# SyncE's first loads ahead of the block of engine programs, and its wait for the store behind the block's closing barrier

## The chip, the cores and the metric

The kernel runs on one core of a Trainium2 chip. The metric is the device time of one execution in microseconds (us); less is better. Engines: TensorE (PE), VectorE (DVE), ScalarE (ACT), GpSimd (POOL), SyncE (SP).

## What is computed

A factorization-machine term over binary features. `x0` is 1024 x 12500 of 0 or 1 (int32), `W` is 12500 x 16 (f32), the output has 1024 numbers.

```python
m = (x0 > 0).astype(W.dtype)
s = m @ W
q = m @ jnp.sum(W * W, axis=-1)
return 0.5 * (jnp.sum(s * s, axis=-1) - q)
```

## The kernel before, in words

The 12500 features are laid out as 97 chunks of 128 rows and a small rest of two partial chunks. For each chunk VectorE makes a bf16 mask (x > 0), and TensorE multiplies it, for 8 tiles of 128 batch rows, with 51 columns: the 16 factors and one column with minus half of the sum of squares, each in three bf16 parts (`wq_parts`). All products accumulate in PSUM (`acc`). At the end VectorE adds the three parts (`sums`), squares and sums (`y`), and y is stored.

The work is written by hand as one program for each engine inside `nc.Block()`; semaphores order them. Entering the block is a branch on each engine that has a program in it; leaving it is a branch to the block's end, where all five engines meet at a barrier.
- SyncE (lines 118 to 127) loads the weights, the rest and 12 chunks as `x_plain` in two loads (line 123), waits for the last closing step of VectorE (`close_done`), stores y (line 126) and waits for the store (line 127, recorded under line 69).
- GpSimd waits for the first of these loads and then issues the others: four of 14 chunks into the two buffers `x_half` (line 144), one of 8 chunks (line 134), five for the trunk of the last 21 chunks (`x_trunk`, line 152) and four for their last batch tile (`x_last`, line 158). The later ones wait until masks have freed a buffer.
- VectorE prepares `wq_parts` from the first load (lines 174 to 193), then makes masks for two chunks at a time (line 196), and closes (lines 246 to 269).
- TensorE follows the masks (line 276).
- ScalarE has no program in the block.

Of the kernel before, what the change touches and what calls it, by code (L numbers as in the profile page):

```python
# [7 lines left out]
ALU = mybir.AluOpType  # L8
AX_X = mybir.AxisListType.X
# [4 lines left out]
P = 128  # L14
BATCH = 1024
TILES = BATCH // P
PARTS = 3
# [39 lines left out]
def build(nc: bass.Bass, x: bass.AP, out: bass.AP):  # L57
# [11 lines left out]
    with ExitStack() as ctx:  # L69
# [46 lines left out]
        block = ctx.enter_context(nc.Block())  # L116

        @block.sync
        def _(sp):
            a, end = W_AT, X_AT  # L120
            for n, k in enumerate(PLAIN_LOADS):
                end += k * BATCH
                sp.dma_start(x_plain[:, a:end], x[:, a:end]).then_inc(plain_loaded[n], 16)
                a = end
            sp.wait_ge(close_done, CLOSE_STEPS)
            sp.dma_start(out, y[:, :]).then_inc(out_stored, 16)
            sp.wait_ge(out_stored, 16)

        @block.gpsimd
        def _(pool):  # L130
            def load_block(n):
                h, c, k = BLOCKS[n]
                at = X_AT + block_start(n) * BATCH
                pool.dma_start(x_half[h][:, c * BATCH:(c + k) * BATCH],  # L134
                             x[:, at:at + k * BATCH]).then_inc(block_loaded[n], 16)

            pool.wait_ge(plain_loaded[0], 16)
            for b in range(2 * TURNS):
                if b >= 2:  # L140

                    pool.wait_ge(mask_ready, PLAIN_PAIRS + (b - 1) * HALF_PAIRS)
                at = X_AT + (PLAIN + b * HALF) * BATCH
                pool.dma_start(x_half[b % 2][:, :], x[:, at:at + HALF * BATCH]).then_inc(half_loaded[b % 2], 16)  # L144

            pool.wait_ge(mask_ready, PLAIN_PAIRS + (2 * TURNS - 1) * HALF_PAIRS)
            load_block(0)
            c = 0
            for n, k in enumerate(TRUNK_LOADS):  # L150
                at = X_AT + MAIN * BATCH + c * TRUNK
                pool.dma_start(x_trunk[:, c * TRUNK:(c + k) * TRUNK],  # L152
                               x[:, at:at + k * TRUNK]).then_inc(trunk_loaded[n], 16)
                c += k
            c = 0
            for n, k in enumerate(LAST_LOADS):
                at = X_AT + MAIN * BATCH + TAIL * TRUNK + c * P
                pool.dma_start(x_last[:, c * P:(c + k) * P], x[:, at:at + k * P]).then_inc(last_loaded[n], 16)  # L158
                c += k

        @block.vector
        def _(dve):

            def w_part(t):
                return wq_parts[:, :, t, 0:FACTORS]

            def q_part(t):
                return wq_parts[:, :, t, FACTORS]

            w = x_plain[:, W_AT:LEFT_AT].bitcast(F32).rearrange("p (c f) -> p c f", f=FACTORS)  # L170

            dve.wait_ge(plain_loaded[0], 16)
            nc.vector.tensor_copy(w_part(0), w).then_inc(prep_done, 1)  # L174
            nc.vector.tensor_tensor(w_sq[:, :, :], w, w, ALU.mult).then_inc(prep_done, 1)  # L175
            dve.wait_ge(prep_done, 1)
            nc.vector.tensor_tensor(w_rest[:, :, :], w, w_part(0), ALU.subtract).then_inc(prep_done, 1)  # L177
            dve.wait_ge(prep_done, 3)
            nc.vector.tensor_copy(w_part(1), w_rest[:, :, :]).then_inc(prep_done, 1)  # L179
            dve.wait_ge(prep_done, 4)  # L180
            nc.vector.tensor_tensor(w_part(2), w_rest[:, :, :], w_part(1), ALU.subtract).then_inc(prep_done, 1)  # L181

            nc.vector.tensor_reduce(q[:, :], w_sq[:, :, :], AX_X, ALU.add).then_inc(prep_done, 1)  # L183
            dve.wait_ge(prep_done, 6)
            nc.vector.tensor_scalar(q_half[:, :], q[:, :], -0.5, None, ALU.mult).then_inc(prep_done, 1)
            dve.wait_ge(prep_done, 7)
            nc.vector.tensor_copy(q_part(0), q_half[:, :]).then_inc(prep_done, 1)
            dve.wait_ge(prep_done, 8)
            nc.vector.tensor_tensor(q_rest[:, :], q_half[:, :], q_part(0), ALU.subtract).then_inc(prep_done, 1)
            dve.wait_ge(prep_done, 9)  # L190
            nc.vector.tensor_copy(q_part(1), q_rest[:, :]).then_inc(prep_done, 1)
            dve.wait_ge(prep_done, 10)
            nc.vector.tensor_tensor(q_part(2), q_rest[:, :], q_part(1), ALU.subtract).then_inc(prep_done, 1)  # L193

            def make_mask(dst, src):
                return nc.vector.tensor_scalar(dst, src, 0.0, None, ALU.is_gt)  # L196

            def pair_mask(slot, h, c):
                src = x_half[h][:, c * BATCH:(c + PAIR) * BATCH]
                make_mask(masks[:, slot, :], src).then_inc(mask_ready, 1)  # L200

            make_mask(mask_left[:, :], x_plain[:, LEFT_AT:X_AT]).then_inc(left_ready, 1)

            k = 0
            for n, count in enumerate(PLAIN_LOADS):
                dve.wait_ge(plain_loaded[n], 16)
                for _ in range(count // PAIR):
                    a = X_AT + k * PAIR * BATCH
                    dve.wait_ge(mask_used, k + 1)
                    make_mask(masks[:, k % RING, :], x_plain[:, a:a + PAIR * BATCH]).then_inc(mask_ready, 1)  # L210
                    k += 1

            with dve.Fori(0, TURNS, 1) as turn:
                for h in range(2):
                    dve.wait_ge(half_loaded[h], (turn + 1) * 16)
                    for n in range(HALF_PAIRS):
                        k = h * HALF_PAIRS + n

                        dve.wait_ge(mask_used, turn * (2 * HALF_PAIRS) + (PLAIN_PAIRS + k + 1))  # L219
                        pair_mask((PLAIN_PAIRS + k) % RING, h, n * PAIR)  # L220

            for b, (h, c, count) in enumerate(BLOCKS):
                dve.wait_ge(block_loaded[b], 16)
                for n in range(count // PAIR):
                    k = block_start(b) // PAIR + n
                    dve.wait_ge(mask_used, k + 1)
                    pair_mask(k % RING, h, c + n * PAIR)

            c = 0
            for n, count in enumerate(TRUNK_LOADS):  # L230
                dve.wait_ge(trunk_loaded[n], 16)
                while count:
                    k = min(PAIR, count)
                    dve.wait_ge(mask_used, PAIRS + c // PAIR + 1)
                    make_mask(masks[:, c // PAIR % RING, 0:k * TRUNK],
                              x_trunk[:, c * TRUNK:(c + k) * TRUNK]).then_inc(mask_ready, 1)
                    c += k
                    count -= k

            def last_mask(n):  # L240
                c, k = sum(LAST_LOADS[:n]), LAST_LOADS[n]
                dve.wait_ge(last_loaded[n], 16)
                make_mask(mask_last[:, c * P:(c + k) * P], x_last[:, c * P:(c + k) * P]).then_inc(last_ready, 1)

            def add_parts(j, k):
                return nc.vector.tensor_reduce(  # L246
                    sums[:, j:j + k, :],
                    acc[:, j:j + k, 0:PARTS * COLS].rearrange("p j (t f) -> p j f t", t=PARTS),
                    AX_X, ALU.add)

            dve.wait_ge(acc_done, 1)
            add_parts(0, TRUNK_TILES).then_inc(close_done, 1)
            dve.wait_ge(close_done, 1)
            half = sums[:, 0:TRUNK_TILES, 0:FACTORS]
            nc.vector.scalar_tensor_tensor(out=half, in0=half, scalar=0.5, in1=half, op0=ALU.mult,  # L256
                                           op1=ALU.mult).then_inc(close_done, 1)
            last_mask(0)
            dve.wait_ge(close_done, 2)
            nc.vector.tensor_reduce(y[:, 0:TRUNK_TILES], sums[:, 0:TRUNK_TILES, :], AX_X,  # L260
                                    ALU.add).then_inc(close_done, 1)
            for n in range(1, len(LAST_LOADS)):
                last_mask(n)

            dve.wait_ge(acc_done, 2)
            add_parts(TRUNK_TILES, 1).then_inc(close_done, 1)
            dve.wait_ge(close_done, 4)
# [6 lines left out]
        def _(pe):  # L274
# [4 lines left out]
            def weights_of(chunk):  # L279
                return wq_parts[:, bass.ds(chunk, 1), :, :].rearrange("p c t f -> p (c t f)")  # L280
# [86 lines left out]
```

## Time and profile before

| what | value |
|---|---|
| median of 3 runs | 128.75 us (128.59 to 128.8) |
| profiled execution, whole time | 128.73 us |
| its span, first to last instruction of the kernel | 126.8 us |
| DMA's share of the chain that ended last | 82% |
| VectorE, TensorE, GpSimd busy | 40%, 31%, 6% of the span |
| HBM read | 52.06 MB, 411 GB/s over the span |

The span counts the kernel's own instructions; the time of an execution also holds what stands behind and before them. The chain is followed back from the last instruction that did work, at each step to what released it.
### The profile page before, as it was taken

What the parts mean: (1) busy time and instruction counts of PE and PEld (TensorE: products, weight loads), DVE (VectorE), ACT (ScalarE), POOL (GpSimd) and SP (SyncE); (2) the same over time, 40 slices, a digit from 0 to 9 for tenths busy, and PEclk for the clock granted to TensorE, in tenths of its full rate; (3) what the DMA queues carried; (4) which work ended last, traced back from release to release, by engine and by line L of the source; (5) the groups of instructions that cost most, each with busy time, mean ns of one, the idle gap of its engine ahead of it and who ended that gap; (6) DMA issues with size and microseconds to landing.
All of it is one profiled execution on the core that took longest, in us unless ns stands there. A gap on an engine that the chain in (4) does not pass through costs nothing.

```text
span 126.8 us, 1938 instructions
## 1 busy us (share of the span) xinstructions
PE 39.9 (31%) x792; PEld 34.8 (27%) x792; DVE 50.7 (40%) x71; POOL 7.8 (6%) x18
## 2 busy tenths in 40 slices
PE   0000000150558800059200185000890721715552
PEld 0000000140447700048100175000770711614541
DVE  0005999751947600067000473001760703332572
POOL 0003000000000100000100004910000000000000
PEclk9999999999999985555955557755559555555555
DMA  4999999997979797979797979796997999999990
GB/s 130 472 423 461 379 310 310 310 275 163 271 163 271 163 271 163 271 163 271 163 271 163 271 163 271 163 244 138 238 238 165 217 217 234 217 200 208 209 169 1
DMA packets 2450, 29.81 MB, mean 235 GB/s; under 512 B 400, under 2 KB 912, under 8 KB 1296
## 3 DMA queue, kind: packets, MB, share of 16 engines
q0 software_dynamic: 2016, 22.28, 83.1%
q1 hardware_dynamic: 432, 7.50, 14.3%
q8 instruction: 1, 0.02, 0.0%
q14 instruction: 1, 0.01, 0.0%
HBM read 52.06 MB, written 0.00 MB: 411 GB/s over the span
## 4 chain that ended last, share of the span: by engine, by line
DMA 82%; PE 6%; DVE 6%; issue 2%; POOL 2%; DVEq 0%
DMA x_half<-x_dram 42%; DMA x_trunk<-x_dram 31%; DMA x_plain<-x_dram 8%; PE acc L276 6%; DVE masks L196 5%; POOL x_trunk L152 1%; DVE sums L246 1%; POOL x_half L134 0%; DVE mask_last L196 0%; DVE sums L256 0%; DVE halves L269 0%; DVEq L219 0%; DVEq L69 0%
## 5 line engine op out<-in xcount | busy, mean ns | idle before, releaser
L276 PE MATMUL acc<-wq_parts,masks 128*128 x755 | 37.7, 219 | 58.9 <-DVE masks L196 58.3
L276 PEld LDWEIGHTS acc<-wq_parts,masks 128*128 128x128 bf16 x755 | 33.3, 118 | 63.3 <-issue 62.8
L196 DVE TENSOR_SCALAR masks<-x_half 128x2048 bf16<-128x2048 bf16 x32 | 21.8, 693 | 43.5 <-DMA x_half<-x_dram 38.3
L196 DVE TENSOR_SCALAR masks<-x_trunk 128x1792 bf16<-128x1792 bf16 (+1 forms) x11 | 6.4, 604 | 13.4 <-DMA x_trunk<-x_dram 12.5
L196 DVE TENSOR_SCALAR masks<-x_plain 128x2048 bf16<-128x2048 int32 x6 | 7.0, 1224 | 4.7 <-DMA x_plain<-x_dram 4.1
L276 PE MATMUL acc<-wq_parts,mask_left 64*128 64x51 bf16 (+1 forms) x16 | 0.6, 217 | 24.2 <-DVE mask_left L196 24.2
L276 PEld LDWEIGHTS acc<-wq_parts,mask_left 64*128 64x128 bf16 (+1 forms) x16 | 0.4, 107 | 24.3 <-DVE wq_parts L193 24.2
L174 DVE CAST wq_parts<-x_plain 128x1584 bf16<-128x1584 f32 x1 | 1.8, 1803 | 11.0 <-DMA x_plain<-x_dram 11.0
L144 POOL DMA_DIRECT2D x_half<-x_dram x4 | 2.3, 566 | 58.6 <-DVE masks L196 47.8
L152 POOL DMA_DIRECT2D x_trunk<-x_dram x5 | 2.7, 556 | 0.0
L158 POOL DMA_DIRECT2D x_last<-x_dram x4 | 2.2, 592 | 0.0
L276 PE MATMUL acc<-wq_parts,mask_last 128*128 128x51 bf16 x21 | 1.6, 223 | 1.4 <-DVE mask_last L196 1.3
L181 DVE TENSOR_TENSOR wq_parts<-w_rest,wq_parts 128x1584 bf16<-128x1584 f32 x1 | 1.8, 1809 | 0.0
L179 DVE CAST wq_parts<-w_rest 128x1584 bf16<-128x1584 f32 x1 | 1.8, 1805 | 0.0
L177 DVE TENSOR_TENSOR w_rest<-x_plain,wq_parts 128x1584 f32<-128x1584 f32 x1 | 1.8, 1803 | 0.0
L175 DVE TENSOR_TENSOR w_sq<-x_plain 128x1584 f32<-128x1584 f32 x1 | 1.8, 1798 | 0.0
L183 DVE TENSOR_REDUCE q<-w_sq 128x99 f32<-128x1584 f32 x1 | 1.8, 1797 | 0.0
L276 PEld LDWEIGHTS acc<-wq_parts,mask_last 128*128 128x128 bf16 x21 | 1.1, 118 | 1.9 <-DVE mask_last L196 1.7
L134 POOL DMA_DIRECT2D x_half<-x_dram x1 | 0.5, 530 | 16.4 <-DVE masks L196 16.4
L196 DVE TENSOR_SCALAR mask_last<-x_last 128x1280 bf16<-128x1280 bf16 (+3 forms) x4 | 1.3, 334 | 0.3
L246 DVE TENSOR_REDUCE sums<-acc 128x119 f32<-128x357 f32 (+1 forms) x2 | 0.7, 370 | 0.9 <-PE acc L276 0.9
L196 DVE TENSOR_SCALAR mask_left<-x_plain 128x768 bf16<-128x768 int32 x1 | 0.7, 710 | 0.0
(13 smaller groups left out, 3.2 us busy)
## 6 DMA issues: line engine op xcount, KB each, us to landing
x_half<-x_dram POOLq DMA_DIRECT2D x4, 3584.0 KB, 27.5
x_plain<-x_dram SPq DMA_DIRECT2D x1, 4096.0 KB, 30.0
x_plain<-x_dram SPq DMA_DIRECT2D x1, 3224.0 KB, 10.2
x_half<-x_dram POOLq DMA_DIRECT2D x1, 2048.0 KB, 20.3
x_trunk<-x_dram POOLq DMA_DIRECT2D x1, 1792.0 KB, 28.2
x_trunk<-x_dram POOLq DMA_DIRECT2D x1, 1344.0 KB, 34.2
x_trunk<-x_dram POOLq DMA_DIRECT2D x1, 896.0 KB, 37.9
x_trunk<-x_dram POOLq DMA_DIRECT2D x1, 448.0 KB, 39.6
```

Source lines behind the costliest of these rows:

```text
L144: pool.dma_start(x_half[b % 2][:, :], x[:, at:at + HALF * BATCH]).then_inc(half_loaded[b % 2], 16)
L152: pool.dma_start(x_trunk[:, c * TRUNK:(c + k) * TRUNK], x[:, at:at + k * TRUNK]).then_inc(trunk_loaded[n], 16)
L158: pool.dma_start(x_last[:, c * P:(c + k) * P], x[:, at:at + k * P]).then_inc(last_loaded[n], 16)
L174: nc.vector.tensor_copy(w_part(0), w).then_inc(prep_done, 1)
L175: nc.vector.tensor_tensor(w_sq[:, :, :], w, w, ALU.mult).then_inc(prep_done, 1)
L177: nc.vector.tensor_tensor(w_rest[:, :, :], w, w_part(0), ALU.subtract).then_inc(prep_done, 1)
L179: nc.vector.tensor_copy(w_part(1), w_rest[:, :, :]).then_inc(prep_done, 1)
L181: nc.vector.tensor_tensor(w_part(2), w_rest[:, :, :], w_part(1), ALU.subtract).then_inc(prep_done, 1)
L183: nc.vector.tensor_reduce(q[:, :], w_sq[:, :, :], AX_X, ALU.add).then_inc(prep_done, 1)
L196: return nc.vector.tensor_scalar(dst, src, 0.0, None, ALU.is_gt)
L246: return nc.vector.tensor_reduce(sums[:, j:j + k, :], acc[:, j:j + k, 0:PARTS * COLS].rearrange("p j (t f) -> p j f t", t=PARTS), AX_X, AL ...
L276: return nc.tensor.matmul(acc[:, j, 0:PARTS * COLS], mask, weights, start=start, stop=stop, skip_group_check=True)
```

## The change

SyncE's two loads are written ahead of the block, so they are in the kernel's common part and not in SyncE's program of the block. The store stays in SyncE's program, which now ends with it. The wait for the store is written behind the block, after its closing barrier, on SyncE alone. All else is the same code with another indentation (the name `weights` in one place is only that). The diff without the changes of indentation:

```diff
-        block = ctx.enter_context(nc.Block())

-        @block.sync
-        def _(sp):
+        def load_plain(sp):
             a, end = W_AT, X_AT
             for n, k in enumerate(PLAIN_LOADS):
                 end += k * BATCH
                 sp.dma_start(x_plain[:, a:end], x[:, a:end]).then_inc(plain_loaded[n], 16)
                 a = end
+
+        load_plain(nc.sync)
+
+        def end_store(sp):
+            sp.wait_ge(out_stored, 16)
+
+        with nc.Block() as block:
+
+            @block.sync
+            def _(sp):
                 sp.wait_ge(close_done, CLOSE_STEPS)
                 sp.dma_start(out, y[:, :]).then_inc(out_stored, 16)
-            sp.wait_ge(out_stored, 16)
...
+        end_store(nc.sync)
```

The instructions of SyncE, its whole program, in the kernel before. A branch is that into or out of the block; the names in brackets are the semaphores that a row waits for, `barrier_..._release` being the release of the first barrier:

```order
L118 UNCONDITIONAL_BRANCH [waits barrier_Pool_Activation_PE_DVE_SP_release]
L123 DMA x_plain<-x_dram 128x6448
L123 DMA x_plain<-x_dram 128x8192
L126 DMA out_dram<-y 128x8 [waits close_done]
L69 UNCONDITIONAL_BRANCH [waits out_stored]
```

The first branch stands ahead of the loads, and the branch to the closing barrier waits for the store. The same program of SyncE in the changed kernel:

```order
L121 DMA x_plain<-x_dram 128x6448 [waits barrier_Pool_Activation_PE_DVE_SP_release]
L121 DMA x_plain<-x_dram 128x8192
L132 UNCONDITIONAL_BRANCH
L135 DMA out_dram<-y 128x8 [waits close_done]
L130 UNCONDITIONAL_BRANCH
```

The loads moved ahead of the first branch and now carry the wait for the release; the last branch waits for nothing. Semaphore instructions are not among these rows: the wait for `out_stored` is one such instruction, the last of SyncE, behind the closing barrier. The rows of TensorE, VectorE and GpSimd are the same as before, in the same order.

## Rows read from the trace of the kernel before

**Rows 1.** The page: its head, and the chain by engine
```profile
span 126.8 us, 1938 instructions
...
## 4 chain that ended last, share of the span: by engine, by line
DMA 82%; PE 6%; DVE 6%; issue 2%; POOL 2%; DVEq 0%
```

**Rows 2.** The chain, first pieces and the last landing: start us, us, what
```profile
0.68 0.07 issue
0.74 10.19 DMA x_plain<-x_dram
10.93 0.30 issue
11.23 26.27 DMA x_half<-x_dram
...
79.78 39.57 DMA x_trunk<-x_dram
119.36 0.02 issue
```

**Rows 3.** Timeline of the start: start us, us, engine, line, op, tile
```profile
0.74 0.85 SPq L123 DMA_DIRECT2D x_plain<-x_dram  x2
...
11.23 1.20 POOL L144 DMA_DIRECT2D x_half<-x_dram  x2 [10.78 <-DMA x_plain<-x_dram]
```

**Rows 4.** The chain, last pieces
```profile
124.43 0.22 DVE sums L246
124.66 0.02 issue
124.68 0.23 DVE halves L269
124.91 0.01 DVEq L69
```

**Rows 5.** Timeline of the end, the store's issue
```profile
124.95 0.35 SPq L126 DMA_DIRECT2D out_dram<-y  x1
```

**Rows 6.** DMA queues (packets, MB, share) and issues: KB each, us to landing
```profile
q0 software_dynamic: 2016, 22.28, 83.1%
q1 hardware_dynamic: 432, 7.50, 14.3%
...
out_dram<-y SPq DMA_DIRECT2D x1, 4.0 KB, 1.4
```

**Rows 7.** Waits of SyncE: us in total, times, longest us
```profile
SPq L126 <- DVE y L269: 123.3, 1, 123.3
SPq L69 <- DMA out_dram<-y: 1.1, 1, 1.1
SPq L360 <- PEq L360: 0.7, 1, 0.7
SPq L69 <- PEq L69: 0.2, 1, 0.2
```

**Rows 8.** The closing barrier, line 69: duration ns min/median/max, first and last start us
```profile
L69 POOLq EVENT_SEMAPHORE  x2: 17/17/17, 126.6 to 126.7; - x2
...
L69 POOLq DRAIN  x1: 42912/42912/42912, 81.5 to 81.5; - x1
...
L69 SPq COMPARE_BRANCH  x1: 33/33/33, 126.4 to 126.4; - x1
L69 SPq DRAIN  x1: 7/7/7, 126.6 to 126.6; - x1
L69 SPq EVENT_SEMAPHORE  x1: 17/17/17, 126.7 to 126.7; - x1
...
L69 PEldq EVENT_SEMAPHORE  x1: 51/51/51, 126.7 to 126.7; - x1
```

**Rows 9.** Waits for the first load: us in total, times, longest us
```profile
DVE wq_parts L174 <- DMA x_plain<-x_dram: 11.0, 1, 11.0
POOL x_half L144 <- DMA x_plain<-x_dram: 10.8, 1, 10.8
```

**Rows 10.** The last loads of GpSimd, x_last
```profile
L158 POOL DMA_DIRECT2D x_last<-x_dram x4: 580/592/604, 80.8 to 82.4; - x4
...
DMA to landing us min/median/max: 41.2/41.5/41.6
```

**Rows 11.** DMA queues in the stretch 123.1 to 124.1 us: packets, MB, share
```profile
q8 instruction: 1, 0.02, 5.9%
```

More of the change, by code:

```diff
@@ L124, in _ @@
                 a = end
-            sp.wait_ge(close_done, CLOSE_STEPS)
-            sp.dma_start(out, y[:, :]).then_inc(out_stored, 16)
+        load_plain(nc.sync)
+        def end_store(sp):
             sp.wait_ge(out_stored, 16)
[L129 to L236, printed above, removed]
-                    c += k
[L238 to L267, printed above, removed]
-            last = sums[:, TRUNK_TILES, 0:FACTORS]
-            nc.vector.tensor_tensor_reduce(out=halves[:, :], in0=last, in1=last, scale=0.5,
-                                           scalar=sums[:, TRUNK_TILES, FACTORS:COLS], op0=ALU.mult, op1=ALU.add,
-                                           accum_out=y[:, TRUNK_TILES:TILES]).then_inc(close_done, 1)
@@ L273, in _ @@
-        @block.tensor
-        def _(pe):
-            def product(j, mask, weights, start=False, stop=False):
-                return nc.tensor.matmul(acc[:, j, 0:PARTS * COLS], mask, weights,
-                                        start=start, stop=stop, skip_group_check=True)
-            def weights_of(chunk):
-                return wq_parts[:, bass.ds(chunk, 1), :, :].rearrange("p c t f -> p (c t f)")
-            pe.wait_ge(prep_done, PREP_STEPS)
-            pe.wait_ge(left_ready, 1)
-            at = 0
-            for n, rows in enumerate(LEFT_ROWS):
-                share = BATCH * rows // P
-                for j in range(TILES):
-                    g, a = j * P // share, at + j * P % share
-                    last = product(j, mask_left[g * rows:(g + 1) * rows, a:a + P],
-                                   wq_parts[g * rows:(g + 1) * rows, CHUNKS + n, :, :].rearrange("p t f -> p (t f)"),
-                                   start=n == 0)
-                last.then_inc(mask_used, 1)
-                at += share
-            with pe.Fori(0, PAIRS // RING, 1) as turn:
-                for s in range(RING):
-                    pe.wait_ge(mask_ready, turn * RING + (s + 1))
-                    for c in range(PAIR):
-                        weights = weights_of(turn * (RING * PAIR) + (s * PAIR + c))
-                        for j in range(TILES):
-                            a = c * BATCH + j * P
-                            last = product(j, masks[:, s, a:a + P], weights)
-                    last.then_inc(mask_used, 1)
-            def trunk_products(slot, c, weights, stop=False):
-                for j in range(TRUNK_TILES):
-                    a = c * TRUNK + j * P
-                    last = product(j, masks[:, slot, a:a + P], weights, stop=stop)
-                return last
-            with pe.Fori(0, TRUNK_PAIRS // RING, 1) as turn:
-                for s in range(RING):
-                    pe.wait_ge(mask_ready, turn * RING + (PAIRS + s + 1))
-                    for c in range(PAIR):
-                        last = trunk_products(s, c, weights_of(turn * (RING * PAIR) + (MAIN + s * PAIR + c)))
-                    last.then_inc(mask_used, 1)
-            pe.wait_ge(mask_ready, PAIRS + TRUNK_PAIRS + 1)
-            trunk_products(TRUNK_PAIRS % RING, 0, weights_of(CHUNKS - 1), stop=True).then_inc(acc_done, 1)
-            c = 0
-            for n, k in enumerate(LAST_LOADS):
-                pe.wait_ge(last_ready, n + 1)
-                for _ in range(k):
-                    last = product(TRUNK_TILES, mask_last[:, c * P:(c + 1) * P], weights_of(MAIN + c),
-                                   stop=c == TAIL - 1)
-                    c += 1
-            last.then_inc(acc_done, 1)
@@ new lines, in build, with _, load_block, w_part @@
+        with nc.Block() as block:
+            @block.sync
+            def _(sp):
+                sp.wait_ge(close_done, CLOSE_STEPS)
+                sp.dma_start(out, y[:, :]).then_inc(out_stored, 16)
+            @block.gpsimd
+            def _(pool):
+                def load_block(n):
+                    h, c, k = BLOCKS[n]
+                    at = X_AT + block_start(n) * BATCH
+                    pool.dma_start(x_half[h][:, c * BATCH:(c + k) * BATCH],
+                                 x[:, at:at + k * BATCH]).then_inc(block_loaded[n], 16)
+                pool.wait_ge(plain_loaded[0], 16)
+                for b in range(2 * TURNS):
+                    if b >= 2:
+                        pool.wait_ge(mask_ready, PLAIN_PAIRS + (b - 1) * HALF_PAIRS)
+                    at = X_AT + (PLAIN + b * HALF) * BATCH
+                    pool.dma_start(x_half[b % 2][:, :], x[:, at:at + HALF * BATCH]).then_inc(half_loaded[b % 2], 16)
+                pool.wait_ge(mask_ready, PLAIN_PAIRS + (2 * TURNS - 1) * HALF_PAIRS)
+                load_block(0)
+                c = 0
+                for n, k in enumerate(TRUNK_LOADS):
+                    at = X_AT + MAIN * BATCH + c * TRUNK
+                    pool.dma_start(x_trunk[:, c * TRUNK:(c + k) * TRUNK],
+                                   x[:, at:at + k * TRUNK]).then_inc(trunk_loaded[n], 16)
+                    c += k
+                c = 0
+                for n, k in enumerate(LAST_LOADS):
+                    at = X_AT + MAIN * BATCH + TAIL * TRUNK + c * P
+                    pool.dma_start(x_last[:, c * P:(c + k) * P], x[:, at:at + k * P]).then_inc(last_loaded[n], 16)
+                    c += k
+            @block.vector
+            def _(dve):
+                def w_part(t):
+                    return wq_parts[:, :, t, 0:FACTORS]
+                def q_part(t):
+                    return wq_parts[:, :, t, FACTORS]
+                w = x_plain[:, W_AT:LEFT_AT].bitcast(F32).rearrange("p (c f) -> p c f", f=FACTORS)
+                dve.wait_ge(plain_loaded[0], 16)
+                nc.vector.tensor_copy(w_part(0), w).then_inc(prep_done, 1)
+                nc.vector.tensor_tensor(w_sq[:, :, :], w, w, ALU.mult).then_inc(prep_done, 1)
+                dve.wait_ge(prep_done, 1)
+                nc.vector.tensor_tensor(w_rest[:, :, :], w, w_part(0), ALU.subtract).then_inc(prep_done, 1)
+                dve.wait_ge(prep_done, 3)
+                nc.vector.tensor_copy(w_part(1), w_rest[:, :, :]).then_inc(prep_done, 1)
+                dve.wait_ge(prep_done, 4)
+                nc.vector.tensor_tensor(w_part(2), w_rest[:, :, :], w_part(1), ALU.subtract).then_inc(prep_done, 1)
+                nc.vector.tensor_reduce(q[:, :], w_sq[:, :, :], AX_X, ALU.add).then_inc(prep_done, 1)
+                dve.wait_ge(prep_done, 6)
+                nc.vector.tensor_scalar(q_half[:, :], q[:, :], -0.5, None, ALU.mult).then_inc(prep_done, 1)
+                dve.wait_ge(prep_done, 7)
+                nc.vector.tensor_copy(q_part(0), q_half[:, :]).then_inc(prep_done, 1)
+                dve.wait_ge(prep_done, 8)
+                nc.vector.tensor_tensor(q_rest[:, :], q_half[:, :], q_part(0), ALU.subtract).then_inc(prep_done, 1)
+                dve.wait_ge(prep_done, 9)
+                nc.vector.tensor_copy(q_part(1), q_rest[:, :]).then_inc(prep_done, 1)
+                dve.wait_ge(prep_done, 10)
+                nc.vector.tensor_tensor(q_part(2), q_rest[:, :], q_part(1), ALU.subtract).then_inc(prep_done, 1)
+                def make_mask(dst, src):
+                    return nc.vector.tensor_scalar(dst, src, 0.0, None, ALU.is_gt)
+                def pair_mask(slot, h, c):
+                    src = x_half[h][:, c * BATCH:(c + PAIR) * BATCH]
+                    make_mask(masks[:, slot, :], src).then_inc(mask_ready, 1)
+                make_mask(mask_left[:, :], x_plain[:, LEFT_AT:X_AT]).then_inc(left_ready, 1)
+                k = 0
+                for n, count in enumerate(PLAIN_LOADS):
+                    dve.wait_ge(plain_loaded[n], 16)
+                    for _ in range(count // PAIR):
+                        a = X_AT + k * PAIR * BATCH
+                        dve.wait_ge(mask_used, k + 1)
+                        make_mask(masks[:, k % RING, :], x_plain[:, a:a + PAIR * BATCH]).then_inc(mask_ready, 1)
+                        k += 1
+                with dve.Fori(0, TURNS, 1) as turn:
+                    for h in range(2):
+                        dve.wait_ge(half_loaded[h], (turn + 1) * 16)
+                        for n in range(HALF_PAIRS):
+                            k = h * HALF_PAIRS + n
+                            dve.wait_ge(mask_used, turn * (2 * HALF_PAIRS) + (PLAIN_PAIRS + k + 1))
+                            pair_mask((PLAIN_PAIRS + k) % RING, h, n * PAIR)
+                for b, (h, c, count) in enumerate(BLOCKS):
+                    dve.wait_ge(block_loaded[b], 16)
+                    for n in range(count // PAIR):
+                        k = block_start(b) // PAIR + n
+                        dve.wait_ge(mask_used, k + 1)
+                        pair_mask(k % RING, h, c + n * PAIR)
+                c = 0
+                for n, count in enumerate(TRUNK_LOADS):
+                    dve.wait_ge(trunk_loaded[n], 16)
+                    while count:
+                        k = min(PAIR, count)
+                        dve.wait_ge(mask_used, PAIRS + c // PAIR + 1)
+                        make_mask(masks[:, c // PAIR % RING, 0:k * TRUNK],
+                                  x_trunk[:, c * TRUNK:(c + k) * TRUNK]).then_inc(mask_ready, 1)
+                        c += k
+                        count -= k
+                def last_mask(n):
+                    c, k = sum(LAST_LOADS[:n]), LAST_LOADS[n]
+                    dve.wait_ge(last_loaded[n], 16)
+                    make_mask(mask_last[:, c * P:(c + k) * P], x_last[:, c * P:(c + k) * P]).then_inc(last_ready, 1)
+                def add_parts(j, k):
+                    return nc.vector.tensor_reduce(
+                        sums[:, j:j + k, :],
+                        acc[:, j:j + k, 0:PARTS * COLS].rearrange("p j (t f) -> p j f t", t=PARTS),
+                        AX_X, ALU.add)
+                dve.wait_ge(acc_done, 1)
+                add_parts(0, TRUNK_TILES).then_inc(close_done, 1)
+                dve.wait_ge(close_done, 1)
+                half = sums[:, 0:TRUNK_TILES, 0:FACTORS]
+                nc.vector.scalar_tensor_tensor(out=half, in0=half, scalar=0.5, in1=half, op0=ALU.mult,
+                                               op1=ALU.mult).then_inc(close_done, 1)
+                last_mask(0)
+                dve.wait_ge(close_done, 2)
+                nc.vector.tensor_reduce(y[:, 0:TRUNK_TILES], sums[:, 0:TRUNK_TILES, :], AX_X,
+                                        ALU.add).then_inc(close_done, 1)
+                for n in range(1, len(LAST_LOADS)):
+                    last_mask(n)
+                dve.wait_ge(acc_done, 2)
+                add_parts(TRUNK_TILES, 1).then_inc(close_done, 1)
+                dve.wait_ge(close_done, 4)
+                last = sums[:, TRUNK_TILES, 0:FACTORS]
+                nc.vector.tensor_tensor_reduce(out=halves[:, :], in0=last, in1=last, scale=0.5,
+                                               scalar=sums[:, TRUNK_TILES, FACTORS:COLS], op0=ALU.mult, op1=ALU.add,
+                                               accum_out=y[:, TRUNK_TILES:TILES]).then_inc(close_done, 1)
+            @block.tensor
+            def _(pe):
+                def product(j, mask, weights, start=False, stop=False):
+                    return nc.tensor.matmul(acc[:, j, 0:PARTS * COLS], mask, weights,
+                                            start=start, stop=stop, skip_group_check=True)
+                def weights_of(chunk):
+                    return wq_parts[:, bass.ds(chunk, 1), :, :].rearrange("p c t f -> p (c t f)")
+                pe.wait_ge(prep_done, PREP_STEPS)
+                pe.wait_ge(left_ready, 1)
+                at = 0
+                for n, rows in enumerate(LEFT_ROWS):
+                    share = BATCH * rows // P
+                    for j in range(TILES):
+                        g, a = j * P // share, at + j * P % share
+                        weights = wq_parts[g * rows:(g + 1) * rows, CHUNKS + n, :, :]
+                        last = product(j, mask_left[g * rows:(g + 1) * rows, a:a + P],
+                                       weights.rearrange("p t f -> p (t f)"),
+                                       start=n == 0)
+                    last.then_inc(mask_used, 1)
+                    at += share
+                with pe.Fori(0, PAIRS // RING, 1) as turn:
+                    for s in range(RING):
+                        pe.wait_ge(mask_ready, turn * RING + (s + 1))
+                        for c in range(PAIR):
+                            weights = weights_of(turn * (RING * PAIR) + (s * PAIR + c))
+                            for j in range(TILES):
+                                a = c * BATCH + j * P
+                                last = product(j, masks[:, s, a:a + P], weights)
+                        last.then_inc(mask_used, 1)
+                def trunk_products(slot, c, weights, stop=False):
+                    for j in range(TRUNK_TILES):
+                        a = c * TRUNK + j * P
+                        last = product(j, masks[:, slot, a:a + P], weights, stop=stop)
+                    return last
+                with pe.Fori(0, TRUNK_PAIRS // RING, 1) as turn:
+                    for s in range(RING):
+                        pe.wait_ge(mask_ready, turn * RING + (PAIRS + s + 1))
+                        for c in range(PAIR):
+                            last = trunk_products(s, c, weights_of(turn * (RING * PAIR) + (MAIN + s * PAIR + c)))
+                        last.then_inc(mask_used, 1)
+                pe.wait_ge(mask_ready, PAIRS + TRUNK_PAIRS + 1)
+                trunk_products(TRUNK_PAIRS % RING, 0, weights_of(CHUNKS - 1), stop=True).then_inc(acc_done, 1)
+                c = 0
+                for n, k in enumerate(LAST_LOADS):
+                    pe.wait_ge(last_ready, n + 1)
+                    for _ in range(k):
+                        last = product(TRUNK_TILES, mask_last[:, c * P:(c + 1) * P], weights_of(MAIN + c),
+                                       stop=c == TAIL - 1)
+                        c += 1
+                last.then_inc(acc_done, 1)
```

## Prediction

> **What bounds the kernel now.** I read the page's head and its chain first, since they say whether there is anything at all for SyncE to win. The span is 126.8 us [rows 1] and the profiled execution took 128.73 us (the table of times), so 1.93 us of the measured time lies outside the span, where no instruction of the kernel stands. DMA holds 82% of the chain [rows 1]: loads of x follow each other from 0.74 us to the last trunk landing at 119.36 us, and only two stretches are something else. One is the start: nothing moves until SyncE's first load is issued at 0.74 us; that load lands 10.19 us later, and the large loads of GpSimd follow from it [rows 2, 3]. The other is the end: the last mask and products, VectorE's closing sums until 124.9 us, then the store [rows 4]. Whatever moves the first load moves all behind it by the same amount; whatever shortens the way from the store to the end is gained at once. The middle, where TensorE waits for masks and VectorE for loads, is not touched: the same instructions stand in the same order on TensorE, VectorE and GpSimd.
>
> Then the end in detail. The store is issued by SyncE at 124.95 us, in 0.35 us [rows 5], and lands 1.4 us after its issue [rows 6]: at about 126.4 us. SyncE waited 1.1 us for it [rows 7]. Only then come SyncE's branch at 126.4 us (33 ns), its drain at 126.6 us, GpSimd's two semaphore instructions that gather and release the engines (126.6 and 126.7 us), and the four releases at 126.7 us, of which TensorE's takes 51 ns and ends the span [rows 8]. So in this kernel the meeting of the five engines stands behind the landing and takes 126.8 - 126.4 = 0.4 us of its own.
>
> **The change, part by part.**
>
> The start. The two loads are no longer behind SyncE's branch into its own program; they follow the first meeting's release directly. They can't go before that meeting: the order of the changed kernel shows the first load with the release as its wait. What can be saved is the branch and no more. The chain gives 0.07 us between the release at 0.68 us and the load's issue at 0.74 us [rows 2], and some of this is the load's own decoding: it stays. Bounds 0 and 0.07 us; I take 0.03. It is carried in full to the end, because everything behind the first load hangs on its landing [rows 2, 3]. SyncE's branch now comes after both loads, issued in 0.85 us [rows 3], and nothing waits for it until close_done at 124.9 us: 123 us of cover [rows 7], so it costs nothing.
>
> What the start can't bring: GpSimd and VectorE wait 10.8 and 11.0 us for that first load, not for their branches [rows 9], so their entry into the block stays hidden.
>
> The end inside the span. SyncE issues the store (124.95 + 0.35 = 125.30 us), branches, drains and meets the others. By the rows the branch-drain-meeting takes 0.4 us with everything else already there, so all engines are released at about 125.7 us, 0.7 us before the landing. All others are early enough: GpSimd's drain ended at 81.5 + 42.9 = 124.4 us [rows 8], VectorE's at 124.9 us. Then SyncE alone waits for the landing at 126.4 us, with one semaphore instruction, for which the rows of that kind say 17 ns [rows 8]. The span ends at about 126.43 us instead of 126.78: 0.35 us less. The work that hides the meeting is the store's own latency; if that cover were gone (a landing within 0.4 us of the issue's end), the 0.35 would go too. Here the cover is 1.1 us [rows 7] against 0.4.
>
> The end outside the span. 128.73 - 126.8 = 1.93 us are left, and no view shows them instruction by instruction. Before, all five engines enter that stretch together at 126.8 us; after, four enter it at about 125.7 us and SyncE at 126.4 us. If the closing work begins with another meeting, what the four do up to it is now hidden under SyncE's wait. Lower bound 0 (each engine's part runs in parallel and SyncE's is the longest). Upper bound 1.1 us, the whole wait that they no longer sit through [rows 7]. The nearest row is the meeting at the end of the span, 0.4 us from landing to last release, most of which is the gathering; I take 0.3 us, near that row and well below the upper bound.
>
> Sum: 0.03 + 0.35 + 0.30 = 0.68 us off the profiled 128.73, which is 128.05 us. The median of the runs is 128.75, 0.02 us above the profiled one, so 128.07 us, or 128.1. From the bounds: 0 + 0.35 + 0 gives 128.40, and 0.07 + 0.35 + 1.1 gives 127.23.
>
> The trace shows 1.93 us behind the last release [rows 1] but not what they hold. The Trainium skill, in "Runtime: NRT & Kernel Launch" (the ~15 us preamble/postamble breakdown), says that behind a kernel stand a barrier of all engines, a reset of semaphores and one more barrier, and prices the walk through the five engines at 44 ns for each of 8 hops. By it no more than the half of the walk that comes before SyncE's turn could be hidden, since the resets come after the barrier: an estimate of 4 x 44 ns = 0.18 us in the place of my 0.3, and 128.2 us in all. The same skill, in "Advanced Engine Details and Errata" (Control Flow Timing), gives about 51 ns for an unconditional branch; with it the start would bring 0.05 us, which is inside the 0.07 of the chain's row.
>
> **The rivals.**
>
> A. Only the span shrinks. The stretch beyond it goes by SyncE's own path and keeps its 1.93 us. For it: no row shows an engine other than SyncE being late there. Against it: the only two meetings that are in the trace both need all five engines, and the first holds SyncE for 0.7 us [rows 7]. It gives 0.03 + 0.35 = 0.38 us, 128.37 us.
>
> B. SyncE's drain holds until the store has landed, so the meeting isn't moved at all. For it: GpSimd's drain was recorded for 42.9 us from 81.5 us, beside its last loads, which land 41.2 to 41.6 us after their issue [rows 8, 10]; a drain can thus stand through an engine's own transfers. Against it: SyncE's drain took 7 ns [rows 8], but only behind a landed store, so that is weak; GpSimd's loads go through the software queue and SyncE's through the hardware queue [rows 6], where the issue ends after 0.35 us while the transfer runs on. It gives the start's 0.03 and the branch's place, at most 0.1, against one more wait at about 0.05: 128.65 us, no change.
>
> C. More is hidden beyond the span, up to the 1.1 us: about 127.4 us. For it, only that 1.93 us is room enough.
>
> D. Slower. Behind the wait SyncE is alone at the end of its program, and the instructions that follow have to be fetched then; before, such a fetch lay inside the meeting or the wait. The trace has one fetch near the end: one packet of 0.02 MB in the instruction queue, 5.9% of 16 engines in 1.0 us, which is 0.94 us [rows 11]. That on SyncE's path, all else as forecast, gives 128.07 + 0.94 = 129.0 us; it turns the sign once a fetch takes more than 0.68 us. Against it: SyncE has five rows of instructions in all, and its exit before shows no hole larger than 0.2 us [rows 8]. The Trainium skill ("Runtime: NRT & Kernel Launch", Instruction fetch mechanics) says that a taken branch to a page that isn't held forces such a fetch; the change leaves SyncE's branches at two, so by that rule too nothing new is fetched.
>
> **How the numbers follow.** Forecast 0.52, A 0.25, B 0.12, C 0.05, D 0.06. A measurement of this kernel can tell about 0.2%, which is 0.26 us, from no change: the line is at 128.49 us. The forecast and C lie clearly below; A (128.37) lies only 0.12 us below, and I give 0.05 of its 0.25 to no change. So faster 0.52 + 0.05 + 0.20 = 0.77, same 0.12 + 0.05 = 0.17, slower 0.06. The range holds the forecast and A, reaches towards B for A's own error and leaves out C and D: 127.75 to 128.55 us. The forecast's own range is 127.9 to 128.25.
>
> **What the changed profile would show.** Start: the first load is issued a few hundredths of a us sooner after the release than 0.07 us, and every later landing is early by as much. End: SyncE's drain at about 125.4 us, the releases at 125.5 to 125.7 us, before the landing; the last instruction is SyncE's semaphore wait at 126.4 us and the span is 126.4 us. If SyncE's drain lasts to 126.4 us, B is right. Beyond the span: time less span falls from 1.93 to about 1.6 us; if it stays 1.93, A is right; if it grows by more than 0.5, D. The forecast is wrong if the store's landing itself moves (1.4 us now), since the end now hangs on it alone, or if a shift of the loads by a few hundredths rearranges the masks behind them by more than that.

## The result, and the profile after

The changed kernel takes 127.94 us (median of 6 runs, 127.58 to 127.99) against 128.69 us (6 runs, 128.59 to 128.8): a ratio of 0.9937, 95% interval 0.9927 to 0.9947. That is 0.75 us or 0.6% faster. 128.1 us had been forecast.

The profiled execution took 127.96 us with a span of 126.5 us (126.53 with one more digit), so 1.43 us lie outside the span. Before it was 128.73 us with a span of 126.78 us, so 1.95 us. In the other five runs of the changed kernel it is 1.38 to 1.41 us; in the 51 runs of the kernel before that accompany the experiments it is 1.76 to 1.98 us, median 1.90. The page's head and the chain by engine, which answer to [rows 1], are as before but for the span:

```profile
span 126.5 us, 1938 instructions
...
DMA 82%; PE 6%; DVE 6%; issue 2%; POOL 2%; DVEq 0%
```

The chain of the changed kernel (start us, us, what), first pieces and last ones, which answer to [rows 2] and [rows 4]:

```profile
0.68 0.07 issue
0.74 10.19 DMA x_plain<-x_dram
10.93 0.30 issue
11.23 26.25 DMA x_half<-x_dram
...
79.81 39.65 DMA x_trunk<-x_dram
119.46 0.02 issue
...
124.78 0.23 DVE halves L277
125.01 0.01 DVEq L130
```

The start has not moved by a hundredth: the release at 0.68 us, 0.07 us of issue, the first load at 0.74 us, 10.19 us to its landing. In this execution the last trunk load landed 0.10 us later than in [rows 2], and all behind it is late by as much; nothing in the change touches that, and the experiments below show the store's issue anywhere from 124.83 to 125.07 us. So the ends are best laid over each other at the store. Its timeline row and its landing, and the waits of SyncE (us in total, times, longest), which answer to [rows 5 to 7]:

```profile
125.05 0.35 SPq L135 DMA_DIRECT2D out_dram<-y  x1
```

```profile
out_dram<-y SPq DMA_DIRECT2D x1, 4.0 KB, 1.4
```

```profile
SPq L135 <- DVE y L277: 123.4, 1, 123.4
SPq L128 <- DMA out_dram<-y: 0.8, 1, 0.8
SPq L371 <- PEq L371: 0.7, 1, 0.7
SPq L130 <- PEq L130: 0.2, 1, 0.2
```

The landing still takes 1.4 us. SyncE's wait for it has shrunk from 1.1 to 0.8 us, because the closing barrier, a drain of 0.12 us, 0.2 us of waiting and some instructions, now lies in front of it. The rows of that barrier (line 130) and of the wait behind it (line 128), which answer to [rows 8]:

```profile
L130 POOLq EVENT_SEMAPHORE  x2: 17/17/17, 125.6 to 125.7; - x2
...
L130 SPq DRAIN  x1: 123/123/123, 125.5 to 125.5; - x1
L130 SPq EVENT_SEMAPHORE  x1: 17/17/17, 125.7 to 125.7; - x1
...
L130 PEldq EVENT_SEMAPHORE  x1: 51/51/51, 125.7 to 125.7; - x1
```

```profile
L128 SPq EVENT_SEMAPHORE  x1: 17/17/17, 126.5 to 126.5; - x1
```

SyncE's drain stands right behind the store's issue and lasts 0.12 us; the store is in flight for 0.9 us more. So this drain of SyncE did not wait for the store, a transfer of its hardware queue. All engines are released at 125.7 us, and SyncE's wait at 126.5 us is the last instruction.

**Behind the span.** The trace also records every update of the semaphores, those behind the kernel's last instruction too. One semaphore that the kernel doesn't use is counted up 18 times there, in two groups of nine. Behind the fifth update of the first group a stretch begins in which some 230 to 250 other semaphores are each written once; it ends before the second group. Laid over each other at the store's landing (us from the landing; 126.40 us before, 126.49 us after), the updates of the one semaphore are:

```
before  first nine   0.624 0.658 0.879 0.923 0.946 1.050 1.090 1.125 1.171
        second nine  1.961 1.995 2.034 2.078 2.101 2.200 2.238 2.272 2.319
after   first nine  -0.466 -0.432 -0.211 -0.168 0.151 0.195 0.233 0.267 0.315
        second nine  1.102 1.136 1.175 1.219 1.242 1.340 1.379 1.413 1.460
```

This reads as a walk: four engines sign one after another, the fifth turns it round, and it goes back through the four; meanwhile the reset of the semaphores begins; then comes the same walk again, and the execution ends with its last update. (If the reported time of the execution is counted from the first instruction of the span, it ends 2.33 us behind the landing before and 1.47 us after.) In the changed kernel four updates come before the landing, and the fifth 0.15 us behind it: that would make SyncE, the engine that waits, the fifth. The experiments below test this. From the landing to the last update the gain is 2.319 - 1.460 = 0.86 us: 0.946 - 0.151 = 0.795 us of it up to the turn, and 0.06 us behind it. The walk takes 0.32 us to the turn in the kernel before, of which the step to the third update alone is 0.22 us.

### The profile page after: what moved, and what is told of

The parts are those of the page before. It is cut to its first block, busy times and chain, and to the rows that moved or that the text cites. A ratio compares the mean times of both kernels' runs of the same rounds, so it can differ in the third digit from the quotient of the medians.

```text
span 126.5 us, 1938 instructions
## 1 busy us (share of the span) xinstructions
PE 40.2 (32%) x792; PEld 35.1 (28%) x792; DVE 50.7 (40%) x71; POOL 7.8 (6%) x18
## 4 chain that ended last, share of the span: by engine, by line
DMA 82%; PE 6%; DVE 6%; issue 2%; POOL 2%; DVEq 0%
DMA x_half<-x_dram 42%; DMA x_trunk<-x_dram 31%; DMA x_plain<-x_dram 8%; PE acc L284 6%; DVE masks L204 5%; POOL x_trunk L160 1%; DVE sums L254 1%; POOL x_half L142 0%; DVE mask_last L204 0%; DVE sums L264 0%; DVE halves L277 0%; DVEq L227 0%; DVEq L130 0%
```

## Experiments

All of them are the changed kernel with the edit shown. The times are medians with the ratio to the kernel before from the same chip. "Tail" is read in the profiled execution of each: us from the store's landing to the last semaphore update; it is 2.32 before and 1.46 after.

**The wait back in the block, the loads ahead of it.**

```diff
                 sp.dma_start(out, y[:, :]).then_inc(out_stored, 16)
+                end_store(sp)
...
-        end_store(nc.sync)
```

> The loads stand ahead of the block as in the changed kernel, the wait for the store is back in SyncE's program, ahead of the closing barrier. The theory: the branch that was taken out of the way of the first load stood beside the load's own decoding, so the first load is again issued at 0.74 us and the time is that of before, 128.7 us (+-0.1). The rival from the prediction: 0.03 us of gain carried to the end, up to 0.07, not to be told in the median but seen as a first load issued at 0.67 to 0.71 us. A second rival: the early loads do bring the gain of 0.75 us by another way; then this kernel runs at 127.9 us.

128.67 us, ratio 1.0002 (0.9993 to 1.0011); tail 2.32. The first load in the timeline of this kernel:

```profile
0.74 0.85 SPq L121 DMA_DIRECT2D x_plain<-x_dram  x2
```

The loads alone do nothing. Moving the first load ahead of the branch saved nothing that the trace can show: with the branch in between and without it 0.07 us pass between the release and the load. What these 0.07 us are made of is not shown.

**The loads back in the block, the wait behind the barrier.**

```diff
-        load_plain(nc.sync)
...
             def _(sp):
+                load_plain(sp)
                 sp.wait_ge(close_done, CLOSE_STEPS)
```

> The wait for the store stands behind the closing barrier on SyncE as in the changed kernel, the loads are back in SyncE's program of the block. The theory: the whole gain is here, 127.9 to 128.0 us; the span ends 1.48 us after the store's issue (1.83 before) and the time outside the span is 1.4 us (1.95 before). The rival, that the loads bring a share: 128.0 to 128.3 us.

127.80 us, 0.1 us below what was expected, ratio 0.9932 (0.9918 to 0.9945); tail 1.46. The first load is issued at 0.74 us here too. The whole gain is in the wait. (The changed kernel, run again with the later ones, gave 127.89 us.)

**Another engine waits for the store.** Four kernels in which only the engine differs that stands behind the barrier until the store has landed:

```diff
-        end_store(nc.sync)
+        end_store(nc.tensor)
```

> The changed kernel, with TensorE instead of SyncE waiting for the store behind the closing barrier. The theory of the walk: behind the kernel the engines meet one after another, TensorE first and SyncE as the turning point, so TensorE as the last to come exposes the whole way to SyncE again: time outside the span 1.75 us (1.4 with SyncE, 1.95 before), about 128.3 us. Rival one, every engine runs its own closing in parallel and only the last to come counts: 1.4 us outside and 127.95 us with any engine. Rival two, SyncE's own path alone got shorter: 1.95 us outside, 128.4 us.

> The changed kernel, with ScalarE waiting for the store behind the closing barrier. The theory of the walk: ScalarE comes second, one step less than TensorE, which also starts later than the others (its release takes 51 ns, theirs 17): time outside the span 1.5 to 1.7 us, between SyncE's 1.4 and TensorE's, about 128.15 us. Rival one: 1.4 us and 127.95 us as with any engine. Rival two: 1.95 us outside, 128.4 us.

> The changed kernel with VectorE waiting for the store behind the closing barrier. The theory of the walk, with TensorE's 1.79 us and ScalarE's 1.64 us from the landing to the last semaphore update and SyncE's 1.46: VectorE comes fourth, right ahead of SyncE, so only its own hop and SyncE's turn lie behind the landing: about 1.53 us, a time of 127.9 to 128.0 us. The rival, that any engine but SyncE costs the same: 1.64 us or more, 128.05 us.

> The changed kernel with GpSimd waiting for the store behind the closing barrier. GpSimd comes third in the walk, and its step was the late one before (0.22 us where the others take 0.02 to 0.04); with ScalarE or TensorE waiting it was 0.04, since GpSimd had long been there. If the lateness is GpSimd's own work between its last instruction and the meeting, it is exposed again here: 1.75 us or more from the landing to the last update, the slowest or second slowest of the five, 128.15 us. If it goes by position alone: 1.58 us, 128.0 us.

> The changed kernel itself, once more, so that the two kernels after it stand beside it on one chip. 127.9 us, 1.4 us outside the span.

| who waits | time, us | ratio (95%) | tail, us |
|---|---|---|---|
| SyncE (changed kernel, again) | 127.89 | 0.9930 (0.9917 to 0.9944) | 1.46 |
| VectorE | 128.01 | 0.9943 (0.9929 to 0.9956) | 1.61 |
| ScalarE | 128.01 | 0.9948 (0.9932 to 0.9963) | 1.64 |
| TensorE | 128.16 | 0.9960 (0.9945 to 0.9975) | 1.79 |
| GpSimd | 128.50 | 0.9981 (0.9972 to 0.9990) | 2.04 |

The span is 126.4 to 126.6 us in all of them, since the last instruction is the wait behind the same landing. GpSimd's and TensorE's wait:

```profile
L128 POOLq EVENT_SEMAPHORE  x1: 17/17/17, 126.5 to 126.5; - x1
```

```profile
L128 PEldq EVENT_SEMAPHORE  x1: 51/51/51, 126.4 to 126.4; - x1
```

The updates of the first walk, again from the landing:

```
VectorE waits  -0.471 -0.437 -0.216  0.203 0.227 0.332 0.371 0.405 0.452
ScalarE waits  -0.470  0.156  0.195  0.239 0.262 0.366 0.406 0.440 0.487
TensorE waits   0.280  0.314  0.353  0.396 0.419 0.524 0.563 0.598 0.644
GpSimd waits   -0.474 -0.440  0.593  0.637 0.660 0.765 0.805 0.839 0.885
```

Where SyncE waits and in the kernel before, the same updates stand in the section on the result. Each engine shows its place: the first late update is the first for TensorE, the second for ScalarE, the third for GpSimd, the fourth for VectorE, the fifth for SyncE. "Any engine costs the same" is refuted, and so is "SyncE's own path alone got shorter", since with ScalarE or VectorE waiting most of the gain is there as well. It is the updates that tell the places apart: the times of VectorE and ScalarE are equal. By the times, TensorE (128.16 us, 128.3 expected) and ScalarE (128.01, 128.15 expected) came out a little faster than expected, and GpSimd (128.50, 128.15 expected) clearly slower; it had been expected to be slow, not by how much. GpSimd is the exception to the order of places: it signs 0.59 us behind the landing, 0.55 us behind the end of its own wait, where the others need 0.1 to 0.2 us. It is what made the third step 0.22 us long in the kernel before, and it is the worst engine to come last. VectorE was expected at 1.53 us and came to 1.61: it signs 0.20 us behind the landing and SyncE turns 0.02 us later, and then 0.105 us pass before the next update, where it is 0.044 us when SyncE itself comes last. That difference is the 0.06 us gained behind the turn. Which engine takes the longer time is not shown: it may be SyncE's answer, or VectorE not yet ready to go on, since the sixth update comes 0.12 to 0.13 us behind the fourth wherever SyncE was waiting.

**More meetings in the cover.** One, two and four more barriers of all engines ahead of SyncE's wait:

```diff
+        nc.all_engine_barrier()
         end_store(nc.sync)
```

> The changed kernel with one more barrier of all engines between the closing barrier and SyncE's wait for the store. A barrier costs about 0.25 us by the rows (drain to next release). The theory: in the changed kernel the four other engines are ready beyond the span 0.3 us before SyncE comes, so one barrier is still hidden: 127.95 us (+-0.1). The rival, that every meeting costs its time wherever it stands: 128.2 us.

> As before with two more barriers ahead of the wait, 0.5 us of meetings. The theory: 0.3 us of it is hidden, about 0.2 us shows: 128.15 us; the span itself is still set by the landing of the store (1.48 us after its issue). The rival: 128.45 us.

> Four more barriers ahead of the wait, 1.0 us of meetings. The theory: the cover is used up, 0.7 us shows, 128.65 us, about the time of before; the last release now comes behind the landing. The rival, each barrier at full price: 128.95 us.

The waits of SyncE and its rows of the added barrier with one barrier more, and its last rows with four more (lines 338 to 341 are the added ones):

```profile
SPq L128 <- DMA out_dram<-y: 0.4, 1, 0.4
SPq L338 <- PEq L338: 0.3, 1, 0.3
SPq L130 <- PEq L130: 0.2, 1, 0.2
```

```profile
L338 SPq DRAIN  x1: 7/7/7, 125.6 to 125.6; - x1
L338 SPq EVENT_SEMAPHORE  x1: 17/17/17, 125.8 to 125.8; - x1
```

```profile
L341 SPq EVENT_SEMAPHORE  x1: 17/17/17, 127.0 to 127.0; - x1
...
L128 SPq EVENT_SEMAPHORE  x1: 17/17/17, 127.0 to 127.0; - x1
```

| barriers added | time, us | ratio (95%) | tail, us | turn of the first walk, us from the landing |
|---|---|---|---|---|
| none (again) | 127.89 | 0.9930 (0.9917 to 0.9944) | 1.46 | 0.151 |
| 1 | 127.89 | 0.9940 (0.9923 to 0.9956) | 1.55 | 0.181 |
| 2 | 128.26 | 0.9965 (0.9953 to 0.9978) | 1.97 | 0.503 |
| 4 | 128.83 | 1.0011 (1.0001 to 1.0020) | 2.52 | 1.155 |

The first barrier takes 0.33 us (SyncE's release at 125.51 and at 125.85 us), and SyncE's wait falls from 0.8 to 0.4 us. Almost all of it is hidden: the turn moves by 0.03 us and the median not at all. That is the cover that the updates showed: with none added, the fourth update stood at -0.168 us and SyncE turned at 0.151; the step between them takes 0.02 us where nothing holds it up, so about 0.30 us were free. The cover is then used up: SyncE no longer comes last, so the 0.06 us behind the turn are paid again, and the tail is 0.09 us longer. The second is paid in full (+0.32 at the turn), the third and fourth as well (+0.65 for two). The mechanism was as expected; the price of one barrier was not 0.25 but 0.33 us, so four of them came to 128.83 and not 128.65 us, and two to 128.26 and not 128.15. (The tail grows by 0.1 us more than the median in each of the three; the next experiment says why.)

**A meeting behind the wait.**

```diff
         end_store(nc.sync)
+        nc.all_engine_barrier()
```

> The changed kernel with one more barrier of all engines behind SyncE's wait, so that the meeting stands behind the landing again, as in the kernel before, with one meeting more in the cover. The theory: all that was gained at the end goes: the span ends about 0.3 us later and the time outside it is 1.95 us again, 128.7 us in all. The rival, that only the place in the span counts and the gain outside it came from something else (fewer instructions of SyncE at its end): span longer by 0.3 but outside 1.4 us, 128.25 us.

128.50 us, ratio 0.9987 (0.9977 to 0.9997); tail 2.31. SyncE's wait and its drain of the added barrier in this kernel:

```profile
L128 SPq EVENT_SEMAPHORE  x1: 17/17/17, 126.3 to 126.3; - x1
...
L339 SPq DRAIN  x1: 7/7/7, 126.4 to 126.4; - x1
```

By the updates the gain is gone when a meeting stands behind the landing again. The kernel with one barrier ahead of the wait has the same instructions, and its tail is 1.55 us: so the place of the meeting decides and not the number of SyncE's instructions.

The time is 0.2 us below the expected 128.7, and the tail alone doesn't show it (2.31 us against 2.32 before), because two differences cancel in it. From the landing to the end of the span 0.29 us pass and not 0.39, since in the kernel before SyncE left by a branch (33 ns) and reached its drain 0.17 us behind the landing, and here it does so 0.07 us behind it. Against that, the second walk starts 0.89 us behind the end of the first, where it is 0.79 in most kernels; with two barriers added it is 0.89 as well. What is left is the reported time of an execution: it can end 0.13 us before the last update (in the profiled executions of this kernel, of those with barriers ahead and of TensorE's), while it agrees with it within 0.02 us in those before and after the change. The other executions of the kernel before spread as much (1.76 to 1.98 us outside the span), so this is not peculiar to these kernels. Why is open, and so is the later second walk; differences of 0.1 us between the times of these kernels are not to be built on.

## Why the prediction was right, and where it missed

The bound was read rightly: SyncE's last wait and the meeting behind it are at the end of the span, and what is hidden there is gained at once. By the steps:

- **The start, 0.03 us: missed.** It is 0. None of the 0.07 us between release and load [rows 2] went away with the branch. The median can't tell 0.03 us from nothing; the row at 0.74 us in the changed kernel and in the experiment with the loads alone shows it. By the branch's price in the Trainium skill, "Advanced Engine Details and Errata" (Control Flow Timing), about 51 ns, the estimate was a load 0.05 us earlier; the row differs, and the row decides.
- **SyncE's program needs no cover at the start: right.** Its later branch is nowhere in the chain.
- **The meeting inside the span, 0.35 us: right.** From the store's issue to the span's end 126.78 - 124.95 = 1.83 us before and 126.53 - 125.05 = 1.48 us after. It rested on the drain not holding for the store; rival B is refuted by that drain's 123 ns at 125.5 us.
- **Outside the span, 0.30 us: right in kind, too small.** It is 1.95 - 1.43 = 0.52 us. The term was taken from a neighbouring row, not worked out, so its size was a guess. The walk to SyncE's turn (0.32 us) is hidden as a whole, and with it the 0.24 us that TensorE takes to sign first; in their place SyncE's own 0.12 us are paid, and behind the turn 0.06 us are gained. The estimate by the Trainium skill, "Runtime: NRT & Kernel Launch" (the ~15 us preamble/postamble breakdown), was 4 hops of 44 ns. Its order of things is what the updates show (a barrier, a reset, a barrier), and so is its price: the second walk of the kernel before takes 0.358 us for 8 hops, 45 ns each on average. But in the first walk GpSimd's step took 221 ns, so four hops were 0.32 us and not 0.18, and the time to the first signature was in neither estimate. That SyncE stands at the turn was an assumption of the prediction, which the experiments with other engines bear out.
- **Rival A** (only the span shrinks, 128.37 us) is refuted by the 1.4 us outside the span in the runs of the changed kernel, **C** and **D** by the same number: neither 1.1 us was gained there nor a fetch paid. (By the prediction's own terms C comes to 128.75 - 0.03 - 0.35 - 1.1 = 127.27 us and not 127.4.)

The sum was 0.68 us and the medians give 0.75. That they lie so near each other is partly luck: laid over each other at the landing, the profiled executions gain 0.86 us, with 0.03 us forecast too much at the start and about 0.2 us too little outside the span. The profiled execution after the change had its loads 0.10 us late, and its time is 0.77 us below that before. Such scatter is in the medians too: the same comparison gave 0.81 us when the changed kernel ran again, and 0.93 us for the kernel with the wait alone moved; the interval of the first one reaches from 0.68 to 0.94 us.

## What to carry to other kernels

In this kernel the wait for the last store need not stand ahead of the closing barrier: on one engine alone, behind the barrier, the store's latency covers the barrier and the engines' first walk up to the turn, here 0.35 + 0.5 us. Cover of this kind is finite and can be counted: here there is room for one barrier of 0.33 us more, but for 0.03 us, and not for two. It was best to let SyncE wait and worst to let GpSimd (0.6 us slower). The load that was moved ahead of a branch gained nothing by that, with the barrier in front of both still there.

## What the runs showed of the hardware

- The engines meet twice behind the kernel, one after another, in the order TensorE, ScalarE, GpSimd, VectorE, SyncE and back (the order is shown for the first walk, by which update comes late). Most hops take 0.02 to 0.05 us; the one behind the turn takes 0.10 us where SyncE was waiting and 0.04 us where it came last.
- When it is the one that waits for the store, GpSimd signs 0.55 us behind the end of its wait, ScalarE 0.12, VectorE 0.15, TensorE 0.20, SyncE 0.12 us.
- SyncE's drain right behind the store's issue takes 0.12 us, and 7 ns in the added barrier, where no issue is just ahead of it; both end while the store is still in flight (0.9 and 0.7 us before its landing). GpSimd's long drain ends 0.61 us behind the last landing of its loads, before and after the change (124.43 against 123.82 us, and 124.53 against 123.92); that it waits for them was not tested.
- A barrier of all engines in the kernel takes 0.33 us when nothing hides it.
